# A transformer of four layers on one core: GpSimd's end steps and residual sums, and the weights' loads and notices, at other places in the slot

## The edit

In the list of a slot, `end` is split: VectorE's statistics stay at `end`, GpSimd's inverse deviation and bias sum become `end_rstd` behind `rstd2`. VectorE's scaling, `end+`, goes to the end of the slot; GpSimd's product and sum become `end_sum`, behind `smaxp`. `xb` moves to the head of the slot, `xb2` behind `op+`, ahead of `rstd2`. SP's loads and notices of weights get other places. No step's work is changed.

```diff
-            end, end2, store = (at(k, s - 2) if last_layer else [] for k in ("end", "end+", "store"))
+            end, end_rstd, end2, end_sum, store = (
+                at(k, s - 2) if last_layer else [] for k in ("end", "end_rstd", "end+", "end_sum", "store"))
             return (
-                at("rstd", s + 3) + part("f2", s - 2, 0) + at("ln", s + 3)
+                at("xb", s - 1) + at("rstd", s + 3) + part("f2", s - 2, 0) + at("ln", s + 3)
                 + part("exp", s, 0) + at("v+", s + 1) + at("w:v", s + 2)
-                + part("exp", s, 1) + at("ot pv+", s - 1) + part("f2", s - 2, 1) + at("w:w2 at+ ot+ at w=w1", s - 1)
-                + part("exp", s, 2) + at("stack>", s + 1) + at("xt", s + 2)
-                + part("exp", s, 3) + at("w=o op", s - 1) + at("hi>", s + 2) + at("row>", s + 1) + at("f2+", s - 2) + end
-                + part("exp", s, 4) + at("op+", s - 1) + part("max", s + 1, 0) + at("w=v xt+", s + 2) + part("pv", s, 0)
-                + part("max", s + 1, 1, 2) + at("w=w2", s - 1)
+                + part("exp", s, 1) + at("ot pv+", s - 1) + at("w=qk", s + 2) + part("f2", s - 2, 1)
+                + at("w:w2 at+ ot+ at", s - 1)
+                + part("exp", s, 2) + at("stack>", s + 1) + at("w=v", s + 2) + at("w=w2 w=w1", s - 1) + at("w:o", s)
+                + at("xt", s + 2)
+                + part("exp", s, 3) + at("op", s - 1) + at("hi>", s + 2) + at("row>", s + 1) + at("w=o", s)
+                + at("f2+", s - 2) + end
+                + part("exp", s, 4) + at("op+ xb2", s - 1) + part("max", s + 1, 0) + at("xt+", s + 2) + part("pv", s, 0)
+                + part("max", s + 1, 1, 2)
                 + part("exp", s, 5) + at("xn2", s - 1)
-                + part("exp", s, 6) + part("max", s + 1, 3, 4) + at("smax> qk y", s + 2) + at("w:qk", s + 3)
-                + part("exp", s, 7) + at("xt2", s - 1) + part("max", s + 1, 5) + at("xb xt2+", s - 1) + at("hi", s + 2)
+                + part("exp", s, 6) + part("max", s + 1, 3, 4) + at("smax>", s + 2) + at("w:qk", s + 3)
+                + at("qk y", s + 2)
+                + part("exp", s, 7) + at("xt2", s - 1) + part("max", s + 1, 5) + at("xt2+", s - 1) + at("hi", s + 2)
                 + part("exp", s, 8) + part("max", s + 1, 6) + part("pv", s, 1) + part("max", s + 1, 7)
-                + part("exp", s, 9) + at("rstd2", s - 1) + part("max", s + 1, 8, 9) + end2 + part("max", s + 1, 10)
-                + part("exp", s, 10) + at("lo", s + 2) + part("max", s + 1, 11) + at("w=qk", s + 3)
+                + part("exp", s, 9) + at("rstd2", s - 1) + end_rstd + part("max", s + 1, 8, 9, 10)
+                + part("exp", s, 10) + at("lo", s + 2) + part("max", s + 1, 11)
                 + part("exp", s, 11) + part("gelu", s - 1, 0, 1) + part("f1", s - 1, 0) + at("negt negt+", s + 1)
-                + part("f1", s - 1, 1) + at("w:w1", s) + part("pv", s, 2) + at("smaxp", s + 2) + at("xn", s + 3)
-                + at("xb2", s - 1) + at("w:o", s) + part("pv", s, 3) + at("v", s + 2) + store)
+                + part("f1", s - 1, 1) + part("pv", s, 2) + at("smaxp", s + 2) + end_sum + at("xn", s + 3)
+                + end2 + part("pv", s, 3) + at("w:w1", s) + at("v", s + 2) + store)
...
-                    elif step == "end":          # in GpSimd's steps
+                    elif step == "end_rstd":
...
-                    elif step == "end+":
+                    elif step == "end_sum":
```

## The program it belongs to

```python
x = L0_attn_x                                    # (16, 256, 128) float32
xn = _layernorm(x)
x = x + encoder(xn) + experts(xn)

def encoder(x):                                  # 4 layers, 16 heads of 8, F = 512
    mask = build_mask(H, T)                      # causal (-inf) and ALiBi
    for i in range(L):
        xn = layer_norm(x, ln1_w[i], ln1_b[i])
        x = x + mha(xn, mask, in_proj_w[i], in_proj_b[i], out_proj_w[i], out_proj_b[i])
        xn = layer_norm(x, ln2_w[i], ln2_b[i])
        h = gelu(xn @ ffn1_w[i].T + ffn1_b[i])
        x = x + (h @ ffn2_w[i].T + ffn2_b[i])
    return layer_norm(x, final_w, final_b)       # the end steps
# experts(xn): one attention of 8 heads, and nothing in it is touched by the change
```

## Baseline

| what | value |
|---|---|
| median of three runs | 1681.04 us |
| profiled execution, its own time | 1679.94 us |
| its span | 1678.0 us |
| granted TensorE clock, mean of the span | 0.947 |
| busy: PE, ACT, DVE, POOL | 86%, 73%, 65%, 36% |
| 1050 to 1100 us: PE, ACT busy, clock | 49.09, 45.94 of 50 us, 1.00 |
| 1400 to 1450 us: PE, ACT busy, clock | 41.76, 36.08 of 50 us, 0.93 |
| POOL, a last-layer slot's end steps | 0.22, 0.71, 0.73 us (`end`: veps, rstd, rest), 0.73, 0.72 us (`end+`: tmp, fo) |
| POOL, `xb` and `xb2` of a slot | 0.87 us each |

### Profiler output for the unedited kernel

One profiled execution on the slowest core, in us unless ns is written; L12 is line 12 of the kernel. 1 busy time (PEld: TensorE's weight loads), 2 busy tenths in 40 slices (PEclk: granted clock), 3 DMA queues, 4 the chain that ended last, 5 costly groups with the idle time before them and its releaser, 6 DMA issues.

```text
span 1678.0 us, 39432 instructions
## 1 busy us (share of the span) xinstructions
PE 1440.4 (86%) x10594; PEld 951.0 (57%) x10720; DVE 1098.3 (65%) x2850; ACT 1220.1 (73%) x2165; POOL 603.1 (36%) x1052
## 2 busy tenths in 40 slices
PE   0678777579999999899999989999998987888784
PEld 0445555346666666566666656666665555555553
DVE  6576666456766777666776666777666666666562
ACT  3233333158999999899999879999998767776673
POOL 5223232223343333343333333333433334433433
PEclk9898989789999999999999999999999989999898
DMA  4333332244444444444444444444445334334320
GB/s 130 104 105 95 94 109 80 58 114 117 131 125 122 131 128 124 130 130 119 128 127 121 134 118 129 128 120 129 128 127 145 89 104 107 101 98 107 106 72 10
DMA packets 106534, 187.78 MB, mean 112 GB/s; under 512 B 20104, under 2 KB 72456, under 8 KB 106448
## 3 DMA queue, kind: packets, MB, share of 16 engines
q1 hardware_dynamic: 91632, 150.45, 32.4%
q0 software_dynamic: 14848, 36.72, 8.0%
HBM read 120.87 MB, written 65.01 MB: 111 GB/s over the span
## 4 chain that ended last, share of the span: by engine, by line
PE 60%; DVE 11%; issue 10%; DMA 9%; POOL 4%; SPq 1%; ACT 1%; POOLq 0%; DVEq 0%; ACTq 0%
PE pvp L1074 12%; PE mxp L1017 10%; PE exp_ps L1051 9%; DVE negm L767 9%; PE dense L1115 5%; PE mxp L1021 4%; PE dense L992 4%; PE mxp L963 4%; DMA blocks<-split_L 4%; PE dense L963 3%; PE dense L1103 3%; PE mxp L1002 2%; DMA split_L<-lo 2%; DMA blocks<-negt 2%; PE mxp L1092 1%
## 5 line engine op out<-in xcount | busy, mean ns | idle before, releaser
L917 ACT ACTIVATE probs<-exp_ps 128x512 f32<-128x512 f32 x896 | 513.1, 592 | 309.7 <-PE exp_ps L1051 307.3
L767 DVE TENSOR_REDUCE negm<-mxp 128x2 f32<-128x512 f32 x896 | 574.0, 685 | 84.7 <-PE mxp L1021 62.8
L1017 PE MATMUL mxp<-blocks,qst 104*128 104x512 f32 x768 | 345.9, 482 | 22.5 <-DMA blocks<-split_L 18.4
L1051 PE MATMUL exp_ps<-qbd_l,kst_l 128*128 128x512 f32 x768 | 350.0, 483 | 13.4 <-ACT exp_ps L942 9.2
L942 ACT ACTIVATE exp_ps<-masktf 128x512 f32<-128x512 f32 x513 | 308.7, 602 | 23.1 <-DVE rest L839 6.8
L1074 PE MATMUL pvp<-probs,vst_l 128*32 128x256 f32 (+1 forms) x4096 | 216.4, 342 | 13.2 <-issue 12.0
L591 POOL TENSOR_TENSOR lo<-y,hi 128x512 fp32r<-128x512 f32 x80 | 102.4, 1280 | 325.5 <-DVE hi L742 325.5
L1021 PE MATMUL mxp<-maskb,identb 128*128 128x256 bf16 (+1 forms) x642 | 201.3, 314 | 0.0
L1017 PEld LDWEIGHTS mxp<-blocks,qst 104*128 104x128 f32 x768 | 153.5, 200 | 71.8 <-issue 32.3
L1074 PEld LDWEIGHTS pvp<-probs,vst_l 128*32 128x32 f32 x4096 | 113.4, 112 | 102.1 <-issue 45.5
L1021 PEld LDWEIGHTS mxp<-maskb,identb 128*128 128x128 bf16 x768 | 76.9, 100 | 156.1 <-issue 142.3
(11 more groups left out here) (99 smaller groups left out, 2019.8 us busy)
## 6 DMA issues: line engine op xcount, KB each, us to landing
split_L<-hi SPq DMA_DIRECT2D x256, 128.0 KB, 2.1
qst<-split_L SPq DMA_DIRECT2D x64, 384.0 KB
kst_l<-split_L SPq DMA_DIRECT2D x64, 384.0 KB
qbd_l<-split_L SPq DMA_DIRECT2D x256, 96.0 KB
split_L<-lo POOLq DMA_DIRECT2D x128, 128.0 KB, 2.2
blocks<-split_L POOLq DMA_DIRECT2D x128, 96.0 KB, 4.4
blocks<-split_L SPq DMA_DIRECT2D x128, 96.0 KB
split_F<-hi SPq DMA_DIRECT2D x64, 128.0 KB, 2.1
```

What stands on the lines that cost most here:

```text
L767: dve.tensor_reduce(heads[:, g, first:first + count], bank[MAX_BANK + k % 3].rearrange("p (h t) -> p h t", h=count), AX.X, ALU.max, negate ...
L917: act.activation(probs[:, g, ch, :], exp_ps[:, k % 2, :], ACT.Exp, scale=plan.scale).then_inc(q.b_exp, 1)
L1017: pe.matmul(o, qst[0:BIAS_END, g, qt * P:(qt + 1) * P], kbd[0:BIAS_END, first:first + count, g, 0:keys], start=True, stop=True, skip_group ...
L1051: last = pe.matmul(o, kst[plan.name][:, s, g, kt * P:(kt + 1) * P], rhs, start=seeder not in ("ACT", "DVE"), stop=True, skip_group_check=True)
```

## A guess before measuring

TensorE was taken to bound the middle layers, and the last layer once `lo` came earlier. 1681 - 53 (last layer) - 15 (layer changes) = 1613, plus 3 for weights beside the stacks: 1616 us, range 1598 to 1642.

## On the chip

New time over old: 0.9448, so faster.

The kernel after takes 1587.25 us (median of four runs, 1586.76 to 1592.22), the kernel before, with a fourth run, 1681.26 us (1675.03 to 1686.84); the ratio is 0.9448, 95% interval 0.941 to 0.9487, a gain of some 94 us where 65 were forecast. The profiled execution took 1587.46 us.

The account below looks back on a forecast made before the run.

Parts of the forecast that it names:

- That TensorE would bound the last layer: Last layer: with `end+` no longer in front of `lo`, TensorE's 18.9 us plus VectorE's extra steps bound a slot, taken as 19.4.
- That `lo` behind `end+` was the whole cause: Last layer: GpSimd stands in `end+` until VectorE has normalised, so `lo` starts 5.1 us late; removing this gives 53 us.
- The size of the last layer's slot: Last layer: a slot takes 23.83 us before and 19.4 after; 12 x 4.4 = 53 us gained.
- The slots that change layer: Three changes of layer: SP waits for wc loads in front of the stack of queries and keys; 3 x 5 = 15 us gained.
- The 3 us added for weights that travel beside the stacks: A charge of 3 us on the forecast time, since weights now travel beside the stacks.
- That `xb2` and the deviation fit ahead of `lo`: GpSimd before `lo`: `xb2` (0.87 us) and `end_rstd`, together 2.5 us, fit into its 3.80 us wait.
- The strongest way to a slower time: `xb2` delays `lo` in 61 slots (+53 us), late `end_sum` holds `xb`, last layer gains nothing: 1719 us; chance of slower 0.03.

## Afterwards

### Why the prediction was right in kind and too small

**The main cause.** The kernel became 94 us faster (1681.26 to 1587.25 us), and 69 of them come from the last layer, where two waits held every slot: `lo`, whose output is written and read back for the next maxima, stood on GpSimd behind the final norm's `end+`, and the residual sum `xb`, for which VectorE's sum `op+` and the maxima wait, stood behind the final norm's `end`. The moves of the final norm's steps alone took the kernel to 0.9595 of its time, 68 us less, and the mean slot of that layer from 24.79 to 19.10 us. With `lo` alone put ahead of `end+` it was 0.9848 (25 us), with GpSimd's `end` alone put behind `xb` 0.9935 (11 us); each leaves the other wait, 22.3 and 23.7 us a slot. Much of the surplus goes with TensorE's clock: in slots at a granted clock of 1.00 the length fell from 23.7 us to 21.4 with `lo` ahead, to 22.2 with `end` behind, and to 19.1 with all the moves, so that the two alone add up to 3.8 of 4.6 us; but either alone left five or six of the twelve slots at a lower clock, and all the moves none. How much the two as a pair would bring, without the later place of VectorE's scaling and GpSimd's product and sum, was not run.

**That TensorE would bound the last layer: right.** The prediction took a slot of 19.4 us once the late `lo` was gone; it was 19.07, with TensorE busy 18.41 of 18.72 us in one of them.

**That `lo` behind `end+` was the whole cause: incomplete.** The prediction named only `lo` behind `end+`. Its forecast for the last layer held up because the change also moves the deviation behind `xb`, which the prediction weighed only as a burden on `lo`; had the change been made without that, the same reasoning would have forecast about 53 us where 25 were measured. The sign was in the trace before: VectorE waited 3.1 us for `xb` in each of eight slots. In eight of the layer's twelve slots, the one that the prediction read among them, this lay off the chain of waits, as the second longest path does; in the other four it was on it.

**The size of the last layer's slot: the step that failed most.** The prediction priced the layer by one slot, 23.83 us. The twelve slots run from 23.68 to 26.9 us and have a mean of 24.79: 12 x 0.96 = 11.5 us too little, and 4 us more since the slot after came out at 19.07, where 19.4 had been taken. So 53 us was 68.7. About 3 of the 11.5 us are the first slot, 26.9 us: its second `lo` is the first to stand behind `end+`, and 178 matmuls lie between its cuts instead of 148. The rest of the spread goes with TensorE's clock, granted at 0.93 or 1.00 in slots of 23.7 to 24.4 us and at 0.86 or 0.87 in slots of 24.8 to 26.1 us; with the waits gone all twelve slots were at 1.00.

**The slots that change layer: the size near, the reason wrong.** 15 us were forecast for three, 17.6 measured. The prediction held that SP waited for the loads of the weights in front of the stack of queries and keys. What TensorE waited for was the notice on the output projection's weights, given behind that stack, and the stack itself waits for the maxima's stacks to land. With that one notice put back, and every load where the change puts it, the ratio went from 0.9448 to 0.9554 and the slots back to about 25 us. By the trace before, the stack was issued 7.30 us after the maxima's first transfer where a layer changes (979.93 to 987.23), 7.02 us after it in an ordinary slot (960.91 to 967.93), and 6.18 us after it where a layer changes with the one notice put back (986.66 to 992.84), when SP waited for no load there: by these, the loads delayed it by 0.3 to 1.1 us, not by 6. The chain of waits of the kernel before puts 5.13 us on the load, since the load landed last; with the notice put back it puts 5.05 us on the maxima's stacks in the same place, and that slot took 24.95 us, as before (24.97).

**The opening: left out.** The right reason would have foretold it. There, at the encoder's start, the same notice stands behind the same stack with no load on the chain of waits; the slot went from 24.05 to 19.17 us, 4.9 us, and with the notice put back it took 23.31.

**The 3 us added for weights that travel beside the stacks: not there.** The slots that change layer are 18.73 to 18.86 us after, like their neighbours.

**That `xb2` and the deviation fit ahead of `lo`: right.** In a middle slot `lo` waited 3.80 us for its input before and 3.7 to 3.9 us after, in the last layer 1.9 us after. The strongest way to a slower time, that `xb2` would delay `lo` and the late `end_sum` the next `xb`, did not come: `xb` follows `end_sum` without a gap (1387.00 us), and VectorE waits for TensorE and not for it. The moves of `xb` and `xb2` alone measured 0.997. They aren't free to leave out, though: in its new place the load of the output projection's weights waits, within the slot, for `xb2` of the layer before, and SP's next transfers stand behind it. With `xb2` at the end of the slot, behind GpSimd's stacks that need those transfers, neither could go on. This is read from the order of the steps, and was not run.

The misses add up: 15.7 for the last layer, 2.6 for the layer changes, 4.9 for the opening and 3 for the charge that did not come are 26 of the 29 us between 1616 and 1587.

### What to carry to other kernels

Where one stage is slower than the others, list every wait that appears in each of its turns, also those off the chain: removing one gives only the distance to the next, and here all the moves brought 68 us where the two tried alone brought 25 and 11. Price a stage by the mean of all its turns, and look at the clock and at the chain of waits of each. On an engine that works strictly in order, a release that costs nothing (a notice, a semaphore) belongs ahead of any step that itself waits.

The Trainium skill, in Perfetto Trace Analysis, section Optimization Strategy, advises for kernels with several regimes to take the gaps of the engine that is to be sped up within the timestamps of one regime, and to find the semaphore behind each. The trace here bears this out in part: in 1400 to 1600 us TensorE's own largest waits for others name the maxima's stacks (11.1 us in seven slots) and VectorE's sum (14.0 us in eight), and one has to follow these to GpSimd's waits to find both causes (61.2 and 24.6 us over eight slots), while GpSimd made up 4% of the whole span's chain.

### What the runs showed of the hardware

A wait can cost more than its own length, when TensorE's clock falls behind it. In the kernel before, a slot of 26.01 us in pieces of about 4 us (stretch, us, PE busy, granted clock, DMA share, GB/s):

```profile
1505.28:1509.28 4.00, 4.00 (x50) 1.00 0.19 67
1509.28:1513.28 4.00, 2.36 (x16) 1.00 0.48 137
1513.28:1517.28 4.00, 2.06 (x9) 0.87 0.49 95
1517.28:1521.28 4.00, 3.62 (x23) 0.50 0.75 188
1521.28:1525.28 4.00, 4.00 (x18) 0.78 0.04 8
1525.28:1529.28 4.00, 4.00 (x32) 1.00 0.32 110
```

TensorE was busy 2.36 and 2.06 of 4.00 us while the stacks travelled; then it ran at 0.50, that is 1.2 GHz, and was back at 2.4 GHz by 1525. Two slots of the same layer that kept 1.00 took 23.69 and 23.71 us. The cleaner pair is the kernel with GpSimd's deviation behind `xb`, where the chain of both kinds of slot runs over the stacks: two neighbours took 22.04 us at clock 1.00 and 25.23 us at 0.86. Of the 3.2 us between them 2.6 lie between the first maximum behind the stacks and GpSimd's product `tmp` (10.07 and 12.65 us), where TensorE works, and the rest ahead of it, where the stacks took 4.17 and 4.86 us to land. A fall to 0.93 cost less: with the moves of `xb` and `xb2` alone ten such slots took 24.1 us in the mean. In the kernel after, all twelve slots are at 1.00.

The Trainium skill, TensorE: Matmul & The Clock Gate, section HAM oscillation — how this bites in real kernels, tells of a kernel whose recurring DMA wait lets the clock fall again in each turn, so that the next turn starts slow. The trace here agrees in kind, with 0.50 granted behind the wait for the stacks; but not every turn fell, since slots at 1.00 stand beside slots at 0.86 in one execution.
